# Attention with 48 tiles: the row maxima are computed two products further ahead from the second group on

## The edit

The tuple says how many maxima stand beside each tile. Beside tiles 14 and 16 there are now two maxima instead of one, and the last two entries go. From tile 14 on each maximum comes one place, and from tile 16 on two places, further up; the last stands beside tile 35 instead of 37. The rows stay at their tiles. GpSimd's `peaks` moves along with the last maximum that it needs: from tile 17 to 16, from 25 to 23, from 29 to 27 and from 37 to 35.

```diff
     beside = [[] for _ in tiles]
     before_tiles = [("max", i) for i in range(HALF_NB)] + [("row", 0)]
-    for n, count in enumerate((3, 3, 2, 0, 1, 1, 2, 1, 1, 1, 1, 1, 1, 2) + (1,) * PER_GROUP * (GROUPS - 2)):
+    for n, count in enumerate((3, 3, 2, 0, 1, 1, 2, 1, 1, 1, 1, 1, 1, 2, 2, 1, 2) + (1,) * (PER_GROUP * (GROUPS - 2) - 5)):
         done = HALF_NB + sum(op == "max" for ops in beside for op, _ in ops)
         beside[n] += [("max", i) for i in range(done, done + count)]
```

## The computation

```python
q = rotate(h_pos @ Wq.T); k = h_pos @ Wk.T; v = h_tok @ Wv.T
att = einsum('bhqd,bhkd->bhqk', q, k) / sqrt(64)
att = att + slope[head] * (query_pos - key_pos)
att = where(key_pos <= query_pos, att, -inf)
att = softmax(att)                     # exp(att - row maximum) / sum
x = x + einsum('bhqk,bhkd->bhqd', att, v) @ Wo.T
```

## Where the time went without the edit

| | before |
|---|---|
| median of 3 runs | 276.51 us (275.90 to 276.99) |
| the profiled execution | 277.12 us |
| span of its slowest core | 275.3 us |
| TensorE matmuls busy | 229.4 us, 83% of the span |
| VectorE busy | 191.3 us, 69% |
| ScalarE busy | 170.0 us, 62% |
| GpSimd busy | 110.6 us, 40% |
| low parts of the probabilities (GpSimd), 48 | 43.7 us, 918 ns each |
| maxima reduced (VectorE), 48 | 25.5 us, 547 ns each |
| TensorE's wait before row products for `peaks`, 125 to 250 us | 5.4 us in 5 waits, the longest 2.8 us |

### Profiler output for the unedited kernel

How to read it: one execution, slowest core, us unless ns; L and a number is a source line. 1 busy time by engine, 2 the same in 40 slices (tenths; PEclk the granted TensorE clock), 3 DMA queues, 4 the chain that set the end, 5 groups by cost and what they waited for, 6 DMA issues and landing times. The chain is left out here.

```text
span 275.3 us, 6493 instructions; the slowest of 8 cores (272.0 to 275.3 us)
## 1 busy us (share of the span) xinstructions
PE 229.4 (83%) x2475; PEld 156.3 (57%) x2475; DVE 191.3 (69%) x534; ACT 170.0 (62%) x404; POOL 110.6 (40%) x194
## 2 busy tenths in 40 slices
PE   0098999999989999898989856878979959978886
PEld 0035666676657877677677733545545434433875
DVE  4547876776467999977777741795996937855664
ACT  4456676776766676444399220648977947888431
POOL 1643000003430004755455510034688998879000
PEclk9999999999999999999999995999997997999999
DMA  3799300000000000000000000000010000000001
GB/s 109 174 279 323 98 2 0 2 0 2 2 2 0 2 1 2 4 2 2 0 2 2 4 8 4 21 0 19 21 38 0 23 0 0 2 1 0 4 2 38
DMA packets 8314, 8.25 MB, mean 30 GB/s; under 512 B 2454, under 2 KB 6614, under 8 KB 8278
## 3 DMA queue, kind: packets, MB, share of 16 engines
q1 hardware_dynamic: 7440, 6.99, 9.1%
q10 hardware_dynamic: 838, 0.79, 1.0%
HBM read 6.73 MB, written 0.26 MB: 25 GB/s over the span
## 5 line engine op out<-in xcount | busy, mean ns | idle before, releaser
L1688 POOL TENSOR_TENSOR probs_lo<-probs,probs_hi 128x512 f16<-128x512 f32 (+3 forms) x48 | 43.7, 918 | 14.4 <-ACT probs_hi L1748 13.3
L1817 DVE TENSOR_REDUCE peak<-att_bank 128x1 f32<-128x512 f32 (+3 forms) x48 | 25.5, 547 | 14.0 <-PE att_bank L1981 12.5
L1747 ACT ACTIVATE probs<-att_bank 128x512 f32<-128x512 f32 (+3 forms) x48 | 23.8, 495 | 10.2 <-PE att_bank L2012 6.2
L732 ACT ACTIVATE off<-gru_bank 128x128 f16<-128x128 f32 x32 | 8.9, 278 | 24.1 <-PE gru_bank L1420 21.1
L1748 ACT ACTIVATE probs_hi<-att_bank 128x512 f16<-128x512 f32 (+3 forms) x48 | 23.7, 494 | 0.0
L1182 PE MATMUL gru_bank<-xT_hi,w_hi 128*128 128x512 f16 x24 | 8.3, 501 | 13.9 <-ACT w_hi L589 13.9
L1978 PE MATMUL att_bank<-k_a,q_a 67*128 67x512 f16 (+3 forms) x48 | 15.9, 340 | 4.5 <-DVE peak L1817 3.1
L1838 DVE RECIPROCAL share<-prob_sums 128x128 f32<-128x128 f32 x16 | 14.7, 936 | 6.3 <-ACT prob_sums L1730 6.2
L2009 PE MATMUL att_bank<-q_a,k_a 97*128 97x512 f16 (+3 forms) x48 | 16.4, 342 | 1.4 <-ACT probs_hi L1748 0.7
L1031 DVE SCALAR_TENSOR_TENSOR off_rh<-gru_bank,by_r 128x128 f16<-128x128 f32 x32 | 9.3, 291 | 11.8 <-PE gru_bank L1230 11.8
L2030 PE MATMUL att_bank<-probs_hi,v_hi 128*128 128x512 f16 (+3 forms) x48 | 16.3, 339 | 0.8 <-POOL probs_lo L1688 0.8
(11 more groups left out here) (348 smaller groups left out, 759.6 us busy)
## 6 DMA issues: line engine op xcount, KB each, us to landing
xT<-in_xT SPq DMA_DIRECT2D x2, 512.0 KB, 8.0
wo_raw<-in_woT SPq DMA_DIRECT2D x2, 512.0 KB, 8.1
w_raw<-in_W ACTq DMA_DIRECT2D x1, 512.0 KB, 10.3
w_raw<-in_W SPq DMA_DIRECT2D x1, 512.0 KB, 4.2
wq_raw<-in_wqT SPq DMA_DIRECT2D x1, 512.0 KB, 6.5
w_raw<-in_w1T SPq DMA_DIRECT2D x1, 512.0 KB, 7.2
w_raw<-in_w2T SPq DMA_DIRECT2D x1, 512.0 KB, 9.6
k_b<-k_a SPq DMA_DIRECT2D x3, 128.0 KB, 2.4
```

The source lines that it names most:

```text
L1688: G.tensor_tensor(tile_view(probs_lo[r], t), tile_view(probs[r], t), tile_view(probs_hi[r], t), ALU.subtract).then_inc(probs_split, 1)
L1747: A(tile_view(probs[r], t), tile, ACT.Exp, scale=SCORE_SCALE)
L1817: V.tensor_reduce(peak[:, c, g, qb:qb + 1], m_bank[turns.index(("max", i)) % 2][:, 0:max_width(i)], AX.X, ALU.max).then_inc(peak_done, 1)
```

## A guess before measuring

The prediction took GpSimd to set the pace, with TensorE waiting on a step late in GpSimd's order. Gains of 1.8 and 0.5 us less a 0.7 us cost gave 1.6 us less: 274.9 us, range 273.2 to 276.9 us.

## Measured

Run time went down by 0.81%.

The changed kernel takes 274.04 us (median, 273.8 to 274.79), against 276.4 us for the kernel before in the same measurements. The ratio is 0.9919, with a 95% interval of 0.9891 to 0.9946: 0.8% faster, clear of the noise, and a gain of about 2.2 us by the ratio. Executions in the slower state, in which the cores of one die show a lower clock, are left out of all medians and ratios here (two of them, in two of the experiments).

What follows compares the result with a forecast made beforehand.

Steps and rivals of the forecast that it cites:

- The 2.78 us don't come back whole, because GpSimd sets the pace.: At tile 26's row product: only part of TensorE's 2.78 us wait is regained, since GpSimd was busy 5.79 of 6 us.
- About 1.8 us are to be had: Tile 28's low part on GpSimd could end at 231.12; TensorE used that tile at 232.94, so about 1.8 us gained.
- The later wait gives some 0.5 of its 0.74 us.: At the same place one group later, TensorE's row product waited 0.74 us; some 0.5 us of it would be gained.
- Four more matmuls cost about 0.7 us.: Around tile 16, two added products and two masks cost about 0.7 us, estimated from a mean of 0.18 us each.
- the stretch at a mean clock of 0.76: From 224 to 230 us, the granted clock averaged 0.76, so TensorE ran partly at 1.2 GHz.
- slower case: GpSimd held back 1.5 us at tile 16, no slack, another 1.2 GHz stretch costing 1.5: near 277.9 us; slower, chance 0.12.

## Looking back

### Why the prediction was right

The prediction said 274.9 us, faster, within 273.2 to 276.9 us. The kernel took 274.04 us. The direction and the places of the gain were right; the sizes of the cost and of both gains were not. Times "after tile 0" below run from the start of TensorE's first product with the values of tile 0 to that of the tile named, as medians of the 8 cores; attention runs so from tile 0 to tile 47.

**The main cause.** In the kernel before, the row product of group 2's late half waited 2.78 us on TensorE for a rounding of the row maxima on GpSimd, whose inputs had been ready for 2.4 us (VectorE ended at 223.43 us, the rounding started at 225.84), but which stood behind a tile's low part (1.16 us) and a weight's low part (0.68 us) in GpSimd's order. The idle time was followed by 3.4 us at 1.2 GHz. The change moves the rounding two tiles up. Three numbers show it. With the rounding alone put back in the changed kernel, the wait (2.68 us) and the low clock came back and the kernel took 275.5 us, with attention up from 65.5 to 67.0 us. With the rounding alone moved up by one tile in the kernel before, and no product moved, it took 274.20 us, 0.9905 of before, as fast as the changed kernel. With the rounding as late as ever and the wait filled with 22 spare matmuls, it took 274.72 us, 1.1 us less in attention.

**"The 2.78 us don't come back whole, because GpSimd sets the pace."** Right. TensorE now waits 1.04, 0.28 and 0.88 us for GpSimd's low parts of tiles 24, 27 and 28. GpSimd's queue was in this stretch what the Trainium skill says of it in "PSUM — Partial Sum Buffer", section "Engine vs sequencer instructions": the queues of ScalarE, VectorE and GpSimd are strict first in, first out. By that rule a ready rounding waits behind whatever stands ahead of it, and the traces agree, with 2.78 us behind two instructions and 1.04 us when it stands ahead of them.

**"About 1.8 us are to be had" by tile 28.** That much can be had, but the change didn't get it: this gain was set 0.5 us too high. Tile 28 came 1.3 us earlier (44.03 us after tile 0, 45.37 before). With the maxima ahead in group 2 alone it came 1.8 us earlier, at 43.56 us. The prediction had left out that the change also pulls the next rounding, for group 3's early half, ahead of the low parts of tiles 27 and 28, where GpSimd is what TensorE waits for; from its start to that of the next instruction it takes 0.3 us. The other 0.2 us haven't been traced to one instruction.

**"The later wait gives some 0.5 of its 0.74 us."** Too small. From tile 28 to the last tile the changed kernel needs 0.86 us less (22.35 before, 21.49 after). With the rounding of group 3's late half alone put back in the changed kernel, attention took 0.6 us more and a wait of 1.08 us returned; the other 0.2 us lie between tiles 28 and 32.

**"Four more matmuls cost about 0.7 us."** This is the step that failed most. The two added products, in tiles 14 and 16, cost nothing that lasts. They held GpSimd's low part of tile 16 back by 0.4 us, but the rounding that used to stand between tiles 16 and 17 had moved ahead, into time in which GpSimd had been idle, and the low part of tile 17 started 25.68 us after tile 0 in both kernels. TensorE's products with the values were 0.6 us late at tile 17 and level again at tile 21. And with the rounding of group 2's late half put back, but the added products left in, tile 28 came at 45.29 us, no later than the 45.37 us of the kernel before. The mean length of four matmuls was taken as time on the path, while in the changed kernel GpSimd worked without a pause from the low part of tile 16 to that of tile 28 and TensorE waited for it in the end.

So the sum of 1.8 + 0.5 - 0.7 = 1.6 us became 1.3 + 0.86 - 0 = 2.2 us, which is what attention lost (67.7 to 65.5 us). A first gain set 0.5 us too high made up for part of a cost set 0.7 us too high and a second gain set 0.36 us too low; that the forecast of 274.9 us came within 0.9 us owes something to this.

**The clock.** The prediction saw the stretch at a mean clock of 0.76 right after the wait but priced it only in its slower case, as a risk. It was a main part of the gain: with the wait filled and everything else as before, attention was 1.1 us shorter, half of the 2.2 us. With the rounding alone moved up it was 2.0 us shorter, which leaves about 0.9 us for the late row product itself. The Trainium skill, in "TensorE: Matmul & The Clock Gate", section "What's actually happening", says that a monitor sets the array's clock by how busy it has recently been, at 1.2 or 2.4 GHz. The traces agree: the lower clock followed the long wait on 8 of 8 cores of the kernel before and of the one with the rounding put back, and on none where the wait was filled or gone.

**The slower case** had three parts: tile 16 held back by 1.5 us, no slack to make it up, and one more stretch at 1.2 GHz. GpSimd's tile 16 came 0.4 us late, it was made up one tile on, and the stretches became fewer, not more. Its 277.9 us is the forecast of 274.9 plus the two 1.5 us; with the 1.8 us that it names, and without the 0.5 and 0.7 us, it would be 277.7 us.

### What to carry to other kernels

When an engine waits long for a tiny step on another engine, look first at what stands ahead of that step in the other engine's own order, and when its inputs were ready: moving one 0.22 us instruction past 1.8 us of work gave as much here as moving twenty-odd products. A row in which TensorE waits and then runs at the lower clock has two prices, and filling the wait with spare matmuls measures the second by itself. Work added on one engine cost nothing here, because another engine set the pace further on; its price is read some tiles later, where the engines meet again, and not from its own length.

### What the runs showed of the hardware

A stretch at the lower clock had a price that could be read off twice. Filling the wait of 2.78 us saved 1.1 us. And in the changed kernel 6 of the 8 cores had such a stretch, of 3.4 us, from about 19 to 22.5 us after tile 0, while core 5 had none there: its tile 16 came at 24.71 us after tile 0 and those of the others at 25.6 to 25.8 us, so it ran 1.0 us ahead, and stayed so to the last tile (64.6 against 65.4 to 65.6 us). Core 7 had none there either, but one of 6.8 us around tile 0, and its tile 1 came 3.03 us after tile 0 instead of 2.08; that is why it ends with the others. So the same program on the same data sizes differs by 1 us between cores, and in these traces the clock is the difference seen. In each of the five other variants that were run one or two cores were likewise spared that stretch, and on all but one of these cores tile 28 came 0.7 to 0.9 us ahead of the median of its kernel's cores. The stage from 204 to 210 us on core 5:

```profile
204.00:210.00 6.00, 5.37 (x39) 2.93 (x40) 4.61 (x10) 4.68 (x12) 5.50 (x10) 1.00 0.00 0
```

And on core 3:

```profile
204.00:210.00 6.00, 5.77 (x34) 2.88 (x32) 3.54 (x8) 3.53 (x9) 4.11 (x9) 0.72 0.00 0
```

Core 7 around tile 0, which starts at 186.41 us there:

```profile
181.00:189.00 8.00, 7.67 (x36) 3.63 (x35) 5.51 (x11) 3.88 (x10) 2.52 (x5) 0.57 0.07 16
```

The stage of core 5 holds 39 matmuls at full clock, that of core 3 holds 34 at 0.72. Why core 5 was spared is not settled. The core that was spared without gaining by it was core 5 with the rounding of group 2's late half put back: after its long wait it had a stretch of 6.8 us at 1.2 GHz, and its tile 28 came 0.9 us later than the median of the cores.
